# Two rows per bn_stats by an interleaved read, and table rows gathered two groups ahead, in a two-layer graph network kernel

## The chip, the cores and the metric

One core of a Trainium2 chip runs the whole kernel. The metric is the device time of one execution, in microseconds (us), as the median of several runs of the same program; less is better. Engines are named as in the profile: PE (TensorE), DVE (VectorE), ACT (ScalarE), POOL (GpSimd), SP (SyncE, which issues most DMAs).

## What is computed

A graph of 50000 nodes with 128 features and 25000 edges (`src`, `dst`, sorted by `dst`), two layers, each followed by a residual sum and a layer norm:

```python
deg = maximum(segment_sum(ones(dst.shape), dst, 50000), 1.0)
norm = deg ** (-0.5)
# layer 1
agg = segment_sum(x[src] * norm[src], dst, 50000) * norm
x = layernorm(x + tanh(agg @ W.T + b))
# layer 2
msg_in = concatenate([x[src], x[dst], edge_attr_64])
m = (silu(msg_in @ w1 + b1) @ w2 + b2) * sigmoid(msg_in @ wg + bg)
agg = segment_sum(m, dst, 50000) / deg
x = layernorm(x + silu(concatenate([x, agg]) @ wu + bu))
```

`layernorm(z)` is (z - mean(z)) / sqrt(var(z) + 1e-5) over the 128 features of a row.

## The kernel before, in words

**Tiling.** Edges are laid out in 200 tiles of 128 slots (126 of them edges), four tiles to a group, 50 groups (G). Nodes come in groups of 512 rows, two to a pair: 49 pairs of 1024 rows, which DVE sees as `[128, 8, 128]` (PT = 8 rows per partition). An edge group is `[128, 4, 128]` (GT = 4).

**Stages.** A prologue builds indices, degree histograms and a table `node_tab` per node in DRAM. While it runs, POOL gathers `x[src]` for all 50 groups (200 indirect DMAs, L1204), and SP stores the result as `src_feat`. The first layer then runs in 62 steps (`step_b(s)`, L543, s from 0). Step s works on edge group g = s - 9 (E0 = 9), so the first nine steps hold nodes alone. The second layer is a separate loop over the 50 groups, after the first has ended, because it gathers rows of `x1_tab` that the first layer stores.

**One step of the first layer, on DVE.** All work of DVE is in one hand-written order. A normalisation batch of up to 28 columns of statistics (4 of an edge group, 8 or 16 of pairs whose first norm is due, 8 or 16 of pairs whose second norm is due) runs as a chain of tiny dependent instructions (`norm_batch_b`, L511): sums of the statistics (L518 to L524), an inverse square root by three Newton steps (`inv_sqrt`, L257 to L262), and the shift (L541). `Chain.link` waits for each link, and calls `beside(i)` between issue and wait, which puts one piece of large work there: the four carries of group g - 1 (L493), the residual of group g - 2 (L499), the first sum of a new pair (L403) and its eight statistics (L409), or, in a step with no new pair, the four edge statistics (L504). After the batch come: the edge statistics, where a pair was started; the weights of group g, from the table rows that POOL gathered (L465, L466), and the one-hot selection matrix (L476); then the second sum of the pair started two steps ago (L416) and its eight statistics (L421). Most steps of the edge loop start one new pair (38 of them do), and in the last steps none is left.

**What a statistic is.** `bn_stats` writes six numbers per partition: count, mean and sum of squared deviations of the elements at even places, and the same three of those at odd places. The kernel before calls it on one row of 128, and joins the two halves in L518 to L524.

**POOL.** In the edge loop POOL issues eight indirect DMAs per group, of 128 rows each: four of table rows (`tabs` from `node_tab`, for `edge_weights(g)`, used in step g + 9), then four of target rows (`bxd` from `x` at `idx_dst`, for `residual_b(g)`, used in step g + 11). Its own queue order is the order of the code. Before the table rows of group g it waits until the weights of group g - 4 are done (NTAB = 4 buffers), before the target rows of group g until group g - 7 has been stored (NXD = 7). In the second layer it issues four gathers of `x1_tab` and four scatters into the output per group, the scatters nine groups late.

**The others.** PE does the segment sums of a group (L908), transposes of normalised nodes (L815), the dense products (L889, L899). ACT does the norms (L703 first norm, L725 second norm, L731 edges), the copies out of PSUM (L713) and the activation functions (L719, L739). ACT waits for the shift of the step's batch before its norms. SP loads node pairs, key rows and source rows and stores results, in a written order.

**The second layer on DVE.** `stats` (L588) takes the four statistics of a group, and for every second group `norm_batch` (L669) runs `sums` (L593) and the inverse root, with nothing beside them.

Of the kernel before, what the change touches and what calls it, by code (L numbers as in the profile page):

```python
# [18 lines left out]
def gnn_kernel(nc, x, src, dst, edge_t, W, b, w1, b1, w2, b2, wg, bg, wu, bu, out):  # L19
    P = 128  # L20
    N, D = x.shape
# [3 lines left out]
    GT = 4  # L25
# [36 lines left out]
    with ctx:  # L62
# [109 lines left out]
        st_b = sb("st_b", [P, NC, 6])  # L172
        tmp_b = sb("tmp_b", [P, 4, NC])
# [41 lines left out]
        class Norm:  # L215
            def __init__(self, name, n):
                self.st = sb(name + "_st", [P, n, 6])
                self.tmp = sb(name + "_tmp", [P, 4, n])
                self.mean, self.var, self.mhalf = (sb(name + t, [P, n]) for t in ("_mean", "_var", "_mhalf"))
# [21 lines left out]
        block = ctx.enter_context(nc.Block())  # L241

# [23 lines left out]
        def _(v):  # L266
# [151 lines left out]
            def second_stat(k, at, t):  # L418
                if t == 0:
                    v.wait_ge(sN["z2"], k + 1)  # L420
                ins = nc.vector.bn_stats(st_b[:, SECOND + at * PT + t, :], nh[k % NH][:, t, :])  # L421
                if t == PT - 1:
# [3 lines left out]
            def first_two(i):  # L426
                if i in (0, 10):
                    first_sum(i // 10)
                elif i < 20:
                    for t in range(PT):  # L430
                        if t == (i % 10) - 1:
                            first_stat(i // 10, i // 10, t)
# [68 lines left out]
            def statistic_b(g, t):  # L501
                if t == 0:
                    v.wait_ge(sB["z"], g + 1)
                ins = nc.vector.bn_stats(st_b[:, t, :], bxd[:, g % NXD, t, :])  # L504
                if t == GT - 1:
# [5 lines left out]
            def norm_batch_b(s, beside):  # L511
# [4 lines left out]
                rstd, st, tmp = rstd_b[q][:, lo:hi], st_b[:, lo:hi, :], tmp_b  # L516
# [771 lines left out]
```

## Time and profile before

| | us |
|---|---|
| median of 3 runs (1418.36 to 1418.48) | 1418.37 |
| the profiled execution | 1416.62 |
| its span, first to last instruction | 1414.9 |
| busy PE / DVE / ACT / POOL | 970.5 / 1124.3 / 715.6 / 1035.0 |
| edge loop of the first layer, from the first edge weights to the last edge norm | 287.39 to 849.34 |
| second layer, from its first transposes to near the end of its products | 867.37 to 1376.56 |

The profiled execution lies 1.75 us under the median, and 1.7 us around its span. Times in the rows are us from the start of the span. "Busy" is the time in which an engine executed something; waiting for a semaphore is idle time, shown in square brackets behind an instruction in a timeline with what ended it ("issue" where the profile shows nothing that was waited for). Listed durations of consecutive instructions on DVE overlap, so the distance from start to start, and not the duration, is what an instruction costs in a row of others. A timeline row with "x8" stands for eight instructions, and its time is that of all.

### The profile page before, as it was taken

To read this page: it belongs to the slowest core of one execution; us is meant where nothing else is said; L and a number is where in the kernel's file an instruction comes from. 1 tells how busy PE (TensorE), PEld (TensorE's weight loads), DVE (VectorE), ACT (ScalarE), POOL (GpSimd) and SP (SyncE) were. 2 spreads that over 40 slices of the span, in tenths; PEclk is the share of its full clock that TensorE was granted. 3 is DMA by queue.
4 is the path that set the end of the run, shared out by engine and by line. 5 is a ranking of instruction groups with operands and counts; after the bars stand their busy time and mean duration, and the time that the engine had idled before them with its cause. 6 is when DMAs were issued, how large, how long until landed. Compare 5 with 4: busy or idle time off the path is not lost. (4 is left out here: it accounts for less than half of the span.)

```text
span 1414.9 us, 22141 instructions
## 1 busy us (share of the span) xinstructions
PE 970.5 (69%) x5915; PEld 779.6 (55%) x5915; DVE 1124.3 (79%) x4820; ACT 715.6 (51%) x1633; POOL 1035.0 (73%) x1011
## 2 busy tenths in 40 slices
PE   4474421457655656666656435999999999999991
PEld 1121421456645645655545334787878878787870
DVE  9999723789999999999999662777777787778772
ACT  0000542768978988969969521234343434343341
POOL 6777777777777777777777746367777777777745
PEclk8566665667878777778868656999999999999995
DMA  5533367777778778787887726455554545454520
GB/s 139 147 103 102 100 183 235 216 242 231 235 243 252 229 240 253 235 258 232 248 255 205 198 52 181 129 155 167 155 168 153 174 149 178 149 175 152 166 73 30
DMA packets 224170, 254.34 MB, mean 180 GB/s; under 512 B 33314, under 2 KB 138623, under 8 KB 224046
## 3 DMA queue, kind: packets, MB, share of 16 engines
q1 hardware_dynamic: 192046, 203.24, 46.2%
q0 software_dynamic: 32000, 49.69, 12.8%
q8 instruction: 48, 0.79, 0.2%
q14 instruction: 76, 0.62, 0.1%
HBM read 164.59 MB, written 91.23 MB: 181 GB/s over the span
## 5 line engine op out<-in xcount | busy, mean ns | idle before, releaser
L1204 POOL DMA_INDIRECT room<-in_x_dram,idx_dst x200 | 219.6, 1098 | 61.0 <-issue 60.6
L1204 POOL DMA_INDIRECT room<-x_tab,idx_x x200 | 192.2, 961 | 97.7 <-issue 59.1
L1204 POOL DMA_INDIRECT tabs<-node_tab,idx_src x200 | 218.0, 1090 | 61.0 <-issue 58.8
L1251 POOL DMA_INDIRECT out_dram<-room,idx_out x200 | 198.9, 995 | 86.3 <-issue 60.2
L703 ACT ACTIVATE room<-room,shift_b,rstd_b 128x128 f32<-128x128 f32 x392 | 155.9, 482 | 200.1 <-DVE shift_b L541 200.0
L1204 POOL DMA_INDIRECT room<-in_x_dram,idx_src x200 | 203.7, 1019 | 68.4 <-issue 60.7
L815 PE MATMUL bank<-ident,room 128*128 128x128 f32 x800 | 146.0, 338 | 120.0 <-ACT room L703 91.1
L908 PE MATMUL bank<-room 128*128 128x128 f32 x400 | 85.4, 381 | 180.4 <-issue 174.3
L815 PEld LDWEIGHTS bank<-ident,room 128*128 128x128 f32 x800 | 122.2, 178 | 129.7 <-ACT room L703 92.7
L908 PEld LDWEIGHTS bank<-room 128*128 128x128 f32 x400 | 73.6, 275 | 189.6 <-issue 184.6
L725 ACT ACTIVATE room<-room,shift_b,rstd_b 128x128 f32<-128x128 f32 x392 | 155.6, 485 | 0.0
L633 DVE SCALAR_TENSOR_TENSOR room<-room,bank 128x128 f32<-128x128 f32 x200 | 69.5, 347 | 97.1 <-PE bank L980 87.6
L889 PEld LDWEIGHTS bank<-wux,room 128*128 128x128 f32 x784 | 131.5, 237 | 7.0
L889 PE MATMUL bank<-wux,room 128*128 128x128 f32 x784 | 127.2, 316 | 0.0
L868 PE MATMUL bank<-bias,onesb 128*128 128x512 bf16 x198 | 88.9, 449 | 47.4 <-DVE room L493 29.8
L409 DVE BATCH_NORM_STATS2 st_b<-room 128x6 f32<-128x128 f32 x392 | 109.2, 284 | 0.0
L403 DVE TENSOR_TENSOR room<-room,plain_h 128x1024 f32<-128x1024 f32 x49 | 59.6, 1217 | 51.4 <-DMA room<-in_x_dram 51.4
L773 ACT ACTIVATE room<-bank,b1c 128x512 f32<-128x512 f32 x50 | 34.4, 687 | 109.9 <-PE bank L953 109.9
L820 PE MATMUL bank<-hot_hi,hot_lo 126*128 126x391 f16 x200 | 64.2, 466 | 35.8 <-DVE hot_hi L316 35.7
L493 DVE SCALAR_TENSOR_TENSOR room<-room,bank 128x128 f32<-128x128 f32 x200 | 69.0, 345 | 19.7 <-PE bank L908 19.1
L731 ACT ACTIVATE room<-room,shift_b,rstd_b 128x128 f32<-128x128 f32 x200 | 81.9, 483 | 5.2 <-DVE shift_b L541 5.1
L793 ACT ACTIVATE room<-room,shift_d,rstd_d 128x128 f32<-128x128 f32 x200 | 81.6, 482 | 2.3 <-DVE shift_d L675 2.3
(216 smaller groups left out, 2565.1 us busy)
## 6 DMA issues: line engine op xcount, KB each, us to landing
x_tab<-room SPq DMA_DIRECT2D x147, 256.0 KB, 5.6
room<-key_rows SPq DMA_DIRECT2D x100, 256.0 KB, 5.8
room<-first_rows SPq DMA_DIRECT2D x100, 256.0 KB, 6.0
room<-in_x_dram SPq DMA_DIRECT2D x97, 256.0 KB, 4.4
out_dram<-room SPq DMA_DIRECT2D x97, 256.0 KB, 2.9
src_feat<-room SPq DMA_DIRECT2D x50, 256.0 KB, 2.4
room<-src_feat SPq DMA_DIRECT2D x50, 256.0 KB, 6.4
room<-x_tab SPq DMA_DIRECT2D x50, 256.0 KB, 2.8
```

What stands on the lines that cost most here:

```text
L409: ins = nc.vector.bn_stats(st_b[:, FIRST + at * PT + t, :], nx[k % NX][:, t, :])
L633: nc.vector.scalar_tensor_tensor(daT[:, u, t * P:(t + 1) * P], dind[:, g % CKEY, t * P:(t + 1) * P], before_it, bank[6][:, t * P:(t + 1) * ...
L703: ins = nc.scalar.activation(nx[k % NX][:, t, :], nx[k % NX][:, t, :], ACT.Identity, bias=shift_b[q][:, c:c + 1], scale=rstd_b[q][:, c:c + 1])
L725: ins = nc.scalar.activation(nh[k % NH][:, t, :], nh[k % NH][:, t, :], ACT.Identity, bias=shift_b[q][:, c:c + 1], scale=rstd_b[q][:, c:c + 1])
L731: ins = nc.scalar.activation(bxd[:, g % NXD, t, :], bxd[:, g % NXD, t, :], ACT.Identity, bias=shift_b[q][:, t:t + 1], scale=rstd_b[q][:, t ...
L793: ins = nc.scalar.activation(dout[:, g % NOUT, t, :], dz[:, g % NZ, t, :], ACT.Identity, bias=shift_d[b % 2][:, at + t:at + t + 1], scale= ...
L815: return nc.tensor.transpose(dest, src_, ident[0:parts, 0:parts])
L868: return mm(dest, onesb[:, :], bias3[:, n, :].unsqueeze(1).to_broadcast([P, GT, D]), start=True, stop=False)
L889: ins = mm(bank[2 + w][:, tile_at(t)], nx1T[:, h % NT, tile_at(t)], wux[:, :], start=False, stop=t == GT - 1)
L908: ins = mm(bank[4 + 2 * (g % 2)][:, tile_at(t)], bxs[:, g % NXS, t, :], bS[:, g % 2, t, :], start=t == 0, stop=t == GT - 1)
L1204: nc.gpsimd.indirect_dma_start(dest, None, table, bass.IndirectOffsetOnAxis(ap=idx[:, at:at + 1], axis=0)).then_inc(s_done, 16)
L1251: nc.gpsimd.indirect_dma_start(out[:, :], bass.IndirectOffsetOnAxis(ap=idx_out[:, at:at + 1], axis=0), dout[:, g % NOUT, t, :], None, boun ...
```

## The change

Three things change. A helper `row_stats` calls `bn_stats` once on two neighbouring rows, with the access pattern turned so that it reads element 0 of row t, element 0 of row t + 1, element 1 of row t, and so on; "even" is then one row and "odd" the other, and the six numbers are three for each. So `st_b` has three columns per row, mean and sum of squared deviations are read off directly, and the joining instructions go. The places of the work beside the chain are renumbered for the shorter chain. And POOL gathers the table rows of groups 0 and 1 first, then table rows of group g + 2 ahead of the target rows of group g.

```diff
-        st_b = sb("st_b", [P, NC, 6])
-        tmp_b = sb("tmp_b", [P, 4, NC])
+        st_b = sb("st_b", [P, NC, 3])
+        tmp_b = sb("tmp_b", [P, NC])
...
+        def row_stats(dest, at, z, t):
+            return nc.vector.bn_stats(dest[:, at + t:at + t + 2, :].rearrange("p t c -> p (t c)"), z[:, t:t + 2, :].rearrange("p t d -> p d t"))
...
-                ins = nc.vector.bn_stats(st_b[:, FIRST + at * PT + t, :], nx[k % NX][:, t, :])
-                if t == PT - 1:
+                ins = row_stats(st_b, FIRST + at * PT, nx[k % NX], t)
+                if t == PT - 2:
...
-                ins = nc.vector.bn_stats(st_b[:, SECOND + at * PT + t, :], nh[k % NH][:, t, :])
+                ins = row_stats(st_b, SECOND + at * PT, nh[k % NH], t)
...
-                ins = nc.vector.bn_stats(st_b[:, t, :], bxd[:, g % NXD, t, :])
+                ins = row_stats(st_b, 0, bxd[:, g % NXD, :, :], t)
...
-                nc.vector.tensor_tensor(tmp[:, 0, lo:hi], st[:, :, 1], st[:, :, 4], ALU.add)
-                nc.vector.tensor_tensor(tmp[:, 1, lo:hi], st[:, :, 1], st[:, :, 4], ALU.subtract)
-                chain.link(nc.vector.tensor_tensor(tmp[:, 2, lo:hi], st[:, :, 2], st[:, :, 5], ALU.add), beside, 0)
-                nc.vector.tensor_scalar(mean_b[:, lo:hi], tmp[:, 0, lo:hi], 0.5, None, ALU.mult)
-                chain.link(nc.vector.scalar_tensor_tensor(tmp[:, 3, lo:hi], tmp[:, 1, lo:hi], D / 4.0, tmp[:, 1, lo:hi], ALU.mult, ALU.mult), beside, 1)
-                chain.link(nc.vector.tensor_tensor(tmp[:, 3, lo:hi], tmp[:, 3, lo:hi], tmp[:, 2, lo:hi], ALU.add), beside, 2)
-                chain.link(nc.vector.tensor_scalar(var_b[:, lo:hi], tmp[:, 3, lo:hi], 1.0 / D, EPS, ALU.mult, ALU.add), beside, 3)
+                chain.link(nc.vector.tensor_scalar(var_b[:, lo:hi], st[:, :, 2], 1.0 / D, EPS, ALU.mult, ALU.add), beside, 0)
+                nc.vector.tensor_scalar(mean_b[:, lo:hi], st[:, :, 1], -1.0, None, ALU.mult)
...
-                inv_sqrt(chain, rstd, var_b[:, lo:hi], mhalf_b[:, lo:hi], tmp[:, 0, lo:hi], beside, 4)
+                inv_sqrt(chain, rstd, var_b[:, lo:hi], mhalf_b[:, lo:hi], tmp, beside, 1)
...
-                    if 7 <= i < 7 + PT:
-                        if now:
-                            first_stat(now[0], 0, i - 7)
-                        elif i < 7 + GT and 0 <= g - 2 < G:
-                            statistic_b(g - 2, i - 7)
+                    if 7 <= i < 7 + PT // 2 and now:
+                        first_stat(now[0], 0, 2 * (i - 7))
+                    if i in ((7, 8) if not now else (11,)) and 0 <= g - 2 < G:
+                        for t in (2 * (i - 7),) if not now else range(0, GT, 2):
+                            statistic_b(g - 2, t)
...
             def stats(nm, at, z, n):
-                for t in range(n):
-                    ins = nc.vector.bn_stats(nm.st[:, at + t, :], z[:, t, :])
+                for t in range(0, n, 2):
+                    ins = row_stats(nm.st, at, z, t)
                 return ins
...
+            def sums(nm, lo, hi):
+                chain.link(nc.vector.tensor_scalar(nm.var[:, lo:hi], nm.st[:, lo:hi, 2], 1.0 / D, EPS, ALU.mult, ALU.add))
+                inv_sqrt(chain, nm.rstd[:, lo:hi], nm.var[:, lo:hi], nm.mhalf[:, lo:hi], nm.tmp[:, lo:hi])
...
-            for g in range(G):
+            def gather_tabs(g):
                 u = g % NTAB
                 if g >= NTAB:
                     pool.wait_ge(sB["w"], g - NTAB + 1)
                 for t in range(GT):
                     gather(tabs[:, u, t, :], node_tab[:, :], idx_src, g, t, sB_tab[u])
+
+            def gather_xd(g):
                 u = g % NXD
                 if g >= NXD:
                     pool.wait_ge(sB_st[u], 16 * (g // NXD))
                 for t in range(GT):
                     gather(bxd[:, u, t, :], x[:, :], idx_dst, g, t, sB_xd[u])
+
+            AHEAD = 2
+            for g in range(AHEAD):
+                gather_tabs(g)
+            for g in range(G):
+                if g + AHEAD < G:
+                    gather_tabs(g + AHEAD)
+                gather_xd(g)
```

## Rows read from the trace of the kernel before

**Rows 1.** The stages by window (from:to, us; busy time and count per engine).
```profile
core 0: us, PE busy (x) PEld busy (x) DVE busy (x) ACT busy (x) POOL busy (x), PEclk, DMA share, GB/s
287.39:781.33 493.94, 302.43 (x1771) 274.06 (x1770) 471.38 (x2228) 412.34 (x993) 387.26 (x351) 0.78 0.78 240
781.33:832.14 50.81, 20.89 (x85) 17.76 (x85) 33.26 (x185) 19.41 (x47) 38.93 (x40) 0.54 0.53 146
832.14:849.34 17.20, 4.36 (x17) 3.71 (x17) 12.58 (x80) 5.42 (x13) 2.17 (x3) 0.50 0.20 50
867.37:1376.56 509.19, 508.49 (x3510) 406.76 (x3511) 378.56 (x1365) 191.21 (x377) 356.73 (x365) 1.00 0.50 153
```

**Rows 2.** Timeline of DVE in one step (start us, us, engine, line, operation).
```profile
562.21 1.64 DVE L421 BATCH_NORM_STATS2 st_b<-room 128x6 f32<-128x128 f32 x8
563.88 0.21 DVE L518 TENSOR_TENSOR tmp_b<-st_b 128x28 f32<-128x28 f32 x1
...
564.36 0.18 DVE L521 TENSOR_SCALAR mean_b<-tmp_b 128x28 f32<-128x28 f32 x1
564.45 0.18 DVE L522 SCALAR_TENSOR_TENSOR tmp_b<-tmp_b 128x28 f32<-128x28 f32 x1
...
566.11 0.68 DVE L499 TENSOR_TENSOR room<-room 128x512 f32<-128x512 f32 x1
...
566.81 1.22 DVE L403 TENSOR_TENSOR room<-room,plain_h 128x1024 f32<-128x1024 f32 x1
...
572.50 1.22 DVE L416 TENSOR_TENSOR room<-room 128x1024 f32<-128x1024 f32 x1
```

**Rows 3.** The same step by window.
```profile
562.21:573.76 11.55, 8.25 (x50) 7.61 (x49) 11.35 (x54) 10.43 (x26) 9.11 (x9) 0.78 0.80 248
```

**Rows 4.** Timeline of POOL and DVE around the gathers.
```profile
275.70 0.94 POOL L1204 DMA_INDIRECT tabs<-node_tab,idx_src  x1 [0.30 <-issue]
...
346.70 1.22 DVE L416 TENSOR_TENSOR room<-room 128x1024 f32<-128x1024 f32 x1
...
347.14 1.60 POOL L1204 DMA_INDIRECT tabs<-node_tab,idx_src  x1 [0.30 <-issue]
...
833.98 0.94 POOL L1204 DMA_INDIRECT room<-in_x_dram,idx_dst  x1 [0.30 <-issue]
```

**Rows 5.** Who waited for whom, DVE, 287 to 836 us.
```profile
DVE idx_x L465 <- DMA tabs<-node_tab,idx_src: 9.8, 5, 3.4
```

**Rows 6.** Timeline of DVE at the end of the edge loop.
```profile
832.14 0.28 DVE L465 CAST idx_x<-tabs 128x4 int32<-128x4 f32 x1 [3.40 <-DMA tabs<-node_tab,idx_src]
...
841.50 0.69 DVE L499 TENSOR_TENSOR room<-room 128x512 f32<-128x512 f32 x1
```

**Rows 7.** Groups of DVE instructions by shape, 150 to 850 us.
```profile
L518 DVE TENSOR_TENSOR tmp_b<-st_b 128x28 f32<-128x28 f32 x38 | 7.9, 208 | 1.3
...
L523 DVE TENSOR_TENSOR tmp_b<-tmp_b 128x28 f32<-128x28 f32 x38 | 6.8, 180 | 0.0
...
L518 DVE TENSOR_TENSOR tmp_b<-st_b 128x4 f32<-128x4 f32 x7 | 1.1, 159 | 0.0
L523 DVE TENSOR_TENSOR tmp_b<-tmp_b 128x4 f32<-128x4 f32 x7 | 1.1, 158 | 0.1
```

**Rows 8.** Groups of statistics on DVE, 287.39 to 832.14 us.
```profile
L409 DVE BATCH_NORM_STATS2 st_b<-room 128x6 f32<-128x128 f32 x304 | 85.0, 284 | 0.0
...
L421 DVE BATCH_NORM_STATS2 st_b<-room 128x6 f32<-128x128 f32 x320 | 65.8, 278 | 1.4
...
L504 DVE BATCH_NORM_STATS2 st_b<-room 128x6 f32<-128x128 f32 x192 | 44.2, 277 | 0.0
```

**Rows 9.** Timeline: last target gather of group 24, its first reader; landing time.
```profile
555.33 1.97 POOL L1204 DMA_INDIRECT room<-in_x_dram,idx_dst  x1 [0.30 <-issue]
...
577.85 0.69 DVE L499 TENSOR_TENSOR room<-room 128x512 f32<-128x512 f32 x1
...
room<-in_x_dram,idx_dst POOLq DMA_INDIRECT x200, 3.6
```

More of the change, by code:

```diff
@@ L216, in __init__ @@
             def __init__(self, name, n):
-                self.st = sb(name + "_st", [P, n, 6])
-                self.tmp = sb(name + "_tmp", [P, 4, n])
-                self.mean, self.var, self.mhalf = (sb(name + t, [P, n]) for t in ("_mean", "_var", "_mhalf"))
+                self.st = sb(name + "_st", [P, n, 3])
+                self.tmp, self.var, self.mhalf = (sb(name + t, [P, n]) for t in ("_tmp", "_var", "_mhalf"))
         cxs, cxd = view(1, CXS, "groups"), view(1, CXD, "groups")
@@ L420, in second_stat @@
                     v.wait_ge(sN["z2"], k + 1)
-                ins = nc.vector.bn_stats(st_b[:, SECOND + at * PT + t, :], nh[k % NH][:, t, :])
-                if t == PT - 1:
+                ins = row_stats(st_b, SECOND + at * PT, nh[k % NH], t)
+                if t == PT - 2:
                     ins.then_inc(s_stat, 1)
@@ L428, in first_two @@
                     first_sum(i // 10)
[L429 to L432, printed above, removed]
+                elif 1 <= i % 10 <= PT // 2:
+                    first_stat(i // 10, i // 10, 2 * (i % 10 - 1))
             v.wait_ge(s_pe0, 5)
@@ L503, in statistic_b @@
                     v.wait_ge(sB["z"], g + 1)
-                ins = nc.vector.bn_stats(st_b[:, t, :], bxd[:, g % NXD, t, :])
-                if t == GT - 1:
+                ins = row_stats(st_b, 0, bxd[:, g % NXD, :, :], t)
+                if t == GT - 2:
                     ins.then_inc(s_stat, 1)
@@ L537, in norm_batch_b @@
                     chain.link(nc.vector.tensor_tensor(rstd_b[q][:, 0:GT], rstd_b[q][:, 0:GT], settled[:, g * GT:(g + 1) * GT],
-                                                       ALU.mult), beside, 14)
+                                                       ALU.mult), beside, 11)
                 else:
-                    beside(14)
-                nc.vector.scalar_tensor_tensor(shift_b[q][:, lo:hi], mean_b[:, lo:hi], -1.0, rstd, ALU.mult, ALU.mult).then_inc(s_norm, 1)
+                    beside(11)
+                nc.vector.tensor_tensor(shift_b[q][:, lo:hi], mean_b[:, lo:hi], rstd, ALU.mult).then_inc(s_norm, 1)
             def step_b(s):
@@ L562, in step_b @@
                 else:
-                    for i in range(15):
+                    for i in range(12):
                         beside(i)
-                if 0 <= g - 2 < G and now:
-                    for t in range(GT):
-                        statistic_b(g - 2, t)
                 for k in now[1:]:
                     first_sum(k)
-                    for t in range(PT):
+                    for t in range(0, PT, 2):
                         first_stat(k, 1, t)
@@ L576, in step_b @@
                     second_sum(k)
-                    for t in range(PT):
+                    for t in range(0, PT, 2):
                         second_stat(k, a, t)
@@ L674, in norm_batch @@
                 sums(norm_d, 0, BT)
-                nc.vector.scalar_tensor_tensor(shift_d[b % 2][:, :], norm_d.mean[:, :], -1.0, norm_d.rstd[:, :],
+                nc.vector.scalar_tensor_tensor(shift_d[b % 2][:, :], norm_d.st[:, :, 1], -1.0, norm_d.rstd[:, :],
                                                ALU.mult, ALU.mult).then_inc(sD["norm"], 1)
```

12 lines of the change are left out of this document (1 added, 11 removed).

## The prediction

> **What bounds the kernel now.** I read the stages by window first, since the shares of the whole span mix two layers, then one step of the edge loop instruction by instruction, then who waits for whom at its end. By stage [rows 1] the 509 us from 867.37 to 1376.56 (the second layer) are PE's: 508.49 us busy at granted clock 1.00, the higher of its two levels, with DVE at 74%. Nothing that makes DVE or POOL cheaper moves that stage. The edge loop of the first layer, from the first edge weights at 287.39 us, is DVE's: 471.38 of 493.94 us busy up to 781.33 us. In the 50.81 us after that DVE is busy for 33.26 and waits.
>
> One step [rows 2, 3] runs from one run of eight L421 statistics to the next, 562.21 to 573.76 us. DVE is busy for 11.35 of these 11.55 us, ACT for 10.43 [rows 3], so ACT is the next limit but not yet one. POOL issues its 400 gathers of this loop from 275.70 to 834.92 us, 559.2 us without a pause [rows 4]. Undisturbed ones take 0.94 us and start 1.25 us apart, which would make 500 us. The other 59 us are gathers held up: the one that began at 347.14 us took 1.60 us beside L416, and ended 0.82 us after L416's end. So L403 and L416 (two operands in SBUF, 1.22 us each) hold gathers, 59 us over 78 of them and 50 L499, and DVE and POOL run at nearly one pace. It is DVE's until the table rows come late: L465 waits for them five times, 9.8 us in all [rows 5], the last at 832.14 us [rows 6].
>
> **The change, part by part.**
>
> (1) Half as many bn_stats, each over 256 elements read alternately from two rows 512 bytes apart. A row costs 0.209 us now (eight in 1.67 us, 562.21 to 563.88), 0.205 on the mean with the edge rows. A contiguous read costs 1.05 ns per element (L403's 1024 in 1.22 us against L499's 512 in 0.68 us), so about 0.07 us of the 0.205 is fixed. No instruction of before reads one strided operand of any length, so the price needs bounds. Lower bound: the read is free of any penalty, 0.07 + 0.27 = 0.34 us for two rows instead of 0.41. Upper bound, from the only strided reads in the trace: L518 takes two operands with 24 bytes between elements, and goes from 159 ns for 4 elements to 208 for 28, or 2.04 ns per element; L523, the same operation on contiguous operands, goes from 158 to 180, or 0.92 [rows 7]. Twice the time per element: 0.07 + 0.53 = 0.60 us for two rows. I take 0.60: an element 512 bytes from the last is no nearer than one 24 bytes away, and L518 is the nearest row.
>
> The Trainium skill (SBUF — State Buffer, Specifications) speaks against this part: SBUF is read in lines of 16 bytes, full speed needs at least two hits on a line, and each crossing to another line pays. Here every element crosses. The rule gives no figure; L518 against L523 agrees with it, for two operands. By the rule the sum is the one below; were it wrong for a single operand, it would be rival A's.
>
> Between 287.39 and 832.14 us there are 304 + 320 + 192 = 816 rows of statistics [rows 8]: 816 x 0.205 = 167.3 us now, 408 x 0.60 = 244.8 us after, so 77.5 us more. (At 0.34 us: 28.6 us less.)
>
> (2) Seven small instructions before the inverse root become two. L518 to L520 go (563.88 to 564.36 us, 0.48), and L522 and L523, at 0.1 each like L521 (564.36 to 564.45); the variance must now be awaited right away, 0.1 back, and the two that stay read strided columns, 28 elements at 1 ns more each, 0.05 back. Net 0.53 us less per batch [rows 2], 49 batches: 26.0 us less.
>
> (3) The stats and carries move between other links of the chain, and with new nodes the edge statistics now run before the shift is written. ACT waits for that shift; it comes after 1.2 us of edge statistics, but the chain ahead of it is three links shorter, and ACT has 1.1 us to spare per step [rows 3]. Nothing.
>
> (4) POOL: table rows two groups earlier, target rows eight gathers (10 us) later. No gather more or less, and no pause between them. The target rows of group 24 were issued by 557.3 us and first read by L499 at 577.85, 20.6 us later; they land in 3.6 us [rows 9]. With 10 us less, 7 us remain, while DVE is the slower. New waits: table rows of group g + 2 now want the weights of group g - 2, and target rows queue behind them. When DVE has just done weights h, POOL may issue tables h + 4 and then targets h + 2, which DVE reads four steps later. Costs nothing. In the DVE-bound loop it earns nothing either, but the lateness of the tables at the end goes.
>
> (5) Sum for the loop. Had the tables never been late, DVE would have had the last weights at 832.14 - 9.8 = 822.3 us. With 77.5 more and 26.0 less that is 873.8 us. From there to the end of the loop 17.20 us pass now (832.14 to 849.34, the end of the edge norms [rows 1]); four batches and three groups in them make it 17.2 - 4 x 0.53 + 3 x 0.38 = 16.2, so 890.0. That is 40.7 us over 849.34. Ahead of the loop the last step with nodes alone adds 8 x 0.60 - 16 x 0.205 - 0.53 = 1.0 us; the steps before it wait for loads, which covers them. Without that cover some 5 us more.
>
> (6) The second layer: each of its 50 groups takes 509.2 / 50 = 10.2 us of PE and 378.6 / 50 = 7.6 us of DVE [rows 1]. DVE's part changes by 0.4 us more; nothing, and only with 2.6 us more would the cover be gone. At the very end DVE's last batches stand in front of the last stores: 0.5 us less for the sums, some 0.2 back for the statistics, 0.3 us less.
>
> Sum: 40.7 + 1.0 - 0.3 = 41.4 us. The profiled execution took 1416.62 us, the median of the runs is 1418.37 us; added to the latter it gives 1460.
>
> **The rivals.**
>
> A. The strided read is free: faster. L518's two operands lie in one small tile, and its second nanosecond may come from the two streams meeting; a single one would pay nothing. Against it: L523's two operands lie just as near each other. Then DVE needs 28.6 + 26.0 = 55 us less in 49 steps, 10.4 us for the step of 11.55, and POOL is the bound. A 1.22 us hold on a 1.25 us pace delays by 0.6 us on the mean: 78 of them 47 us, 50 L499 some 9, so 556 instead of 559 us. Here the new order pays: after POOL's last gather only targets are awaited. Now 849.34 - 834.92 = 14.4 us follow; then an estimated 4.5 to L499 of the last group (between the landing and what two thin DVE steps leave over) and 7.84 - 0.6 from there (841.50 [rows 6] to 849.34), 11.7. With 1 us at the end: 1418.4 - 3 - 2.7 - 1 = 1412. If the gathers fall between the holds it is DVE's pace, some 44 us less than POOL's now: 1371.
>
> B. In A, phase turns against it. From L403's end (568.03 us) to L416's end (573.72) are 5.69 us [rows 2], four gathers and 0.69, which is the hold seen. Shorter by some 0.65 us, it lands on 5.0: just above, the hold is near zero, just below it is a full 1.2 us. At 1.2 instead of 0.69, 39 times: 20 us worse, 1432, slower than before although DVE has less to do.
>
> C. Half the penalty, 1.5 times the time per element: 0.47 us for two rows, 191.8 us instead of 167.3 for the loop, which eats (2). DVE keeps its pace: 1415 to 1418. This is the point of decision: above 0.47 us for two rows the change loses, below it POOL decides.
>
> **How the numbers follow.** A measurement of this kernel tells about 0.2% (2.8 us) from no change. Forecast 0.56, A 0.33, B 0.06, C 0.05. Slower: forecast and most of B, 0.60. Faster: A and a little of C, 0.35. The same: the rest of C and a little of B, 0.05. The forecast's own range is 1444 (0.56 us for two rows, 16 us less) to 1474 (0.62, and the steps at the start uncovered). Since A holds a third, the range reaches down into it: 1395 leaves out A's best part, some 0.1, and 1474 about 0.07 above.
>
> **What would show it.** Right: bn_stats of 256 elements 0.6 us apart in the run after L416, steps of about 13 us, DVE without a pause to 870 us, POOL pausing for weights, no wait of L465 for tables, PE's 509 us unchanged. Wrong: 0.34 us apart; then POOL without a pause, L499 waiting for the landing of targets, and an end of the loop near 843 us. Also wrong: a change in the second layer's 10.2 us per group.

## The result, and the profile after

The change makes the kernel 1.1% faster: 1403.71 us median of 4 runs (1399.72 to 1406.27) against 1418.42 (1418.36 to 1419.12, 4 runs), a ratio of 0.9893 with a 95% interval of [0.9867, 0.9918]. The forecast was 1460; rival A, at 1412, came nearest. The profiled execution took 1405.09 us, with a span of 1403.4. In the code after, the first sum is L405 (was L403), the second L418 (was L416), all bn_stats are L243, the variance is L518 and the mean L519; POOL's gathers are L1187.

From the page of the kernel after, the engines and three groups:

```profile
PE 952.1 (68%) x5915; PEld 768.2 (55%) x5915; DVE 1044.8 (74%) x3768; ACT 712.1 (51%) x1633; POOL 1028.8 (73%) x1011
...
L1187 POOL DMA_INDIRECT room<-in_x_dram,idx_dst x200 | 218.0, 1090 | 61.0 <-issue 61.0
...
L1187 POOL DMA_INDIRECT tabs<-node_tab,idx_src x200 | 215.0, 1075 | 60.9 <-issue 60.9
...
L243 DVE BATCH_NORM_STATS2 st_b<-room 128x6 f32<-128x256 f32 x492 | 191.0, 422 | 1.7
```

DVE is busy for 79.5 us less than before, and the time fell by 11.5 (of the profiled executions): DVE has stopped being the bound. POOL's 400 gathers still have nothing before them but their own 0.3 us of issue.

The stages after, by window: to the last edge weights, from there to the end of the edge norms, and a stretch of the second layer as long as that in [rows 1]:

```profile
core 0: us, PE busy (x) PEld busy (x) DVE busy (x) ACT busy (x) POOL busy (x), PEclk, DMA share, GB/s
285.10:823.54 538.44, 321.14 (x1862) 284.69 (x1860) 462.85 (x1759) 427.95 (x1038) 420.33 (x388) 0.78 0.78 234
823.54:839.04 15.50, 4.36 (x17) 3.72 (x17) 10.99 (x62) 7.07 (x17) 4.72 (x5) 0.50 0.29 76
857.50:1366.69 509.19, 508.49 (x3510) 406.85 (x3511) 354.90 (x1133) 191.16 (x377) 355.37 (x365) 1.00 0.51 153
```

The third line answers to the last of [rows 1]: PE's 3510 matmuls take the same 508.49 us at granted clock 1.00, though DVE does 24 us less. So the whole gain lies ahead of the second layer, and in the edge loop DVE now stands idle for 76 of 538 us.

Who waited for whom on DVE, 270 to 840 us:

```profile
DVE room L499 <- DMA room<-in_x_dram,idx_dst: 44.8, 23, 4.5
DVE room L493 <- PE bank L891: 18.4, 11, 2.1
DVE room L405 <- DMA room<-in_x_dram: 3.6, 2, 3.3
```

The wait of L465 for table rows [rows 5] is gone, and L499's wait for target rows, which rival A named, has come.

One step on DVE and POOL, timeline:

```profile
562.46 0.69 DVE L499 TENSOR_TENSOR room<-room 128x512 f32<-128x512 f32 x1 [2.97 <-DMA room<-in_x_dram,idx_dst]
...
563.17 1.22 DVE L405 TENSOR_TENSOR room<-room,plain_h 128x1024 f32<-128x1024 f32 x1
...
563.22 1.98 POOL L1187 DMA_INDIRECT room<-in_x_dram,idx_dst  x1 [0.30 <-issue]
...
564.42 0.43 DVE L243 BATCH_NORM_STATS2 st_b<-room 128x6 f32<-128x256 f32 x1
564.77 0.17 DVE L262 TENSOR_TENSOR tmp_b<-rstd_b 128x28 f32<-128x28 f32 x1
...
568.09 2.16 POOL L1187 DMA_INDIRECT tabs<-node_tab,idx_src  x1 [0.30 <-issue]
...
568.23 1.22 DVE L418 TENSOR_TENSOR room<-room 128x1024 f32<-128x1024 f32 x1
569.48 1.43 DVE L243 BATCH_NORM_STATS2 st_b<-room 128x6 f32<-128x256 f32 x4
570.94 0.18 DVE L518 TENSOR_SCALAR var_b<-st_b 128x28 f32<-128x28 f32 x1
...
578.79 1.22 DVE L418 TENSOR_TENSOR room<-room 128x1024 f32<-128x1024 f32 x1
```

Start to start a two-row bn_stats costs 0.35 us (564.42 to 564.77), not 0.60. A step without a wait is 10.56 us long (L418 from 568.23 to 578.79) where it was 11.55. And the gather that meets L405 or L418 takes 1.98 or 2.16 us in place of 0.94: it ends 0.80 or 0.81 us after the sum has. The bn_stats hold none.

The end of the edge loop, timeline (last target gather; the last group's residual, norms; the first gather of the second layer):

```profile
828.67 0.95 POOL L1187 DMA_INDIRECT room<-in_x_dram,idx_dst  x1 [0.30 <-issue]
...
832.41 0.69 DVE L499 TENSOR_TENSOR room<-room 128x512 f32<-128x512 f32 x1
...
837.39 1.65 ACT L714 ACTIVATE room<-room,shift_b,rstd_b 128x128 f32<-128x128 f32 x4 [0.95 <-DVE shift_b L536]
...
841.60 0.94 POOL L1187 DMA_INDIRECT room<-x_tab,idx_x  x1 [11.98 <-DMA x_tab<-room]
```

**Accounting.** POOL's timeline divides the span: the start of the first gather of the loop, the 400 gathers (how much longer than 0.945 us they took together is "held", pauses for data are "paused"), the distance to the first gather of the second layer, and the rest. I summed the rows of each trace that way (a pause counts beyond the 0.3 us of issue). In every kernel the loop is 499 us plus what is held and paused. The column "start" is of the same kind: POOL issues the 200 gathers of `x[src]` without a pause, in every kernel from 10.9 or 11.0 us on, and what these are held for is 14.7 us before, 14.1 after, 9.5 in e4_split4 and 8.4 in e5_inter. The experiments in the rows are told below.

| kernel | start | loop | held | paused | to next gather | rest | span | median, us |
|---|---|---|---|---|---|---|---|---|
| before | 275.7 | 559.2 | 60.1 | 0 | 16.9 | 563.0 | 1414.9 | 1418.42 |
| after | 275.0 | 554.6 | 55.5 | 0 | 12.0 | 561.8 | 1403.4 | 1403.71 |
| e1_stats_only | 275.9 | 551.8 | 52.7 | 0 | 15.2 | 561.6 | 1404.4 | 1408.47 |
| e2_order_only | 273.3 | 558.2 | 59.2 | 0 | 14.0 | 562.4 | 1408.0 | 1414.57 |
| e4_split4 | 270.4 | 553.2 | 54.1 | 0 | 11.9 | 561.7 | 1397.2 | 1397.91 |
| e5_inter | 269.2 | 530.8 | 31.8 | 0 | 11.8 | 561.3 | 1373.1 | 1374.29 |
| e6_more2 | 276.1 | 543.6 | 44.6 | 0 | 11.8 | 561.3 | 1392.8 | 1397.8 |
| e7_more5 | 275.7 | 561.5 | 62.3 | 0 | 12.1 | 561.5 | 1410.7 | 1411.53 |
| e8_ahead1 | 274.9 | 554.5 | 55.4 | 0 | 11.8 | 561.6 | 1402.8 | 1402.36 |
| e9_inter_before | 270.9 | 545.1 | 31.5 | 14.6 | 35.4 | 564.5 | 1415.9 | 1415.81 |
| e10_flat | 276.1 | 567.0 | 68.0 | 0 | 11.8 | 561.2 | 1416.1 | 1419.4 |

Before to after: -0.7 (start), -4.6 (loop), -5.0 (16.95 to 11.98, to the next gather), -1.2 (rest), in all the 11.5 us between the profiled executions. The medians lie 14.7 apart: the profiled run of before is 1.8 us under its median, that of after 1.4 above.

### The profile page after: what moved, and what is told of

Read it like the earlier page. It is cut to its first block and busy times, and to the rows that moved or that the text cites. A ratio compares the mean times of both kernels' runs of the same rounds, so it can differ in the third digit from the quotient of the medians.

```text
span 1403.4 us, 21051 instructions
## 1 busy us (share of the span) xinstructions
PE 952.1 (68%) x5915; PEld 768.2 (55%) x5915; DVE 1044.8 (74%) x3768; ACT 712.1 (51%) x1633; POOL 1028.8 (73%) x1011
## 5 line engine op out<-in xcount | busy, mean ns | idle before, releaser
L1187 POOL DMA_INDIRECT room<-in_x_dram,idx_dst x200 | 218.0, 1090 | 61.0 <-issue 61.0
L1187 POOL DMA_INDIRECT room<-x_tab,idx_x x200 | 191.8, 959 | 93.1 <-issue 59.1
L1187 POOL DMA_INDIRECT tabs<-node_tab,idx_src x200 | 215.0, 1075 | 60.9 <-issue 60.9
L1187 POOL DMA_INDIRECT room<-in_x_dram,idx_src x200 | 203.1, 1016 | 68.3 <-issue 60.7
L798 PE MATMUL bank<-ident,room 128*128 128x128 f32 x800 | 142.0, 329 | 126.4 <-ACT room L686 96.8
L243 DVE BATCH_NORM_STATS2 st_b<-room 128x6 f32<-128x256 f32 x492 | 191.0, 422 | 1.7
L798 PEld LDWEIGHTS bank<-ident,room 128*128 128x128 f32 x800 | 116.0, 172 | 139.3 <-ACT room L686 102.5
L405 DVE TENSOR_TENSOR room<-room,plain_h 128x1024 f32<-128x1024 f32 x49 | 59.8, 1221 | 57.3 <-DMA room<-in_x_dram 57.3
L714 ACT ACTIVATE room<-room,shift_b,rstd_b 128x128 f32<-128x128 f32 x200 | 82.0, 483 | 19.3 <-DVE shift_b L536 19.3
L803 PE MATMUL bank<-hot_hi,hot_lo 126*128 126x391 f16 x200 | 49.3, 376 | 51.5 <-DVE hot_hi L318 51.4
L762 ACT ACTIVATE room<-bank 128x512 f32<-128x512 f32 x50 | 29.9, 597 | 104.3 <-PE bank L945 104.3
```

The lines of the kernel that those rows point to most:

```text
L243: return nc.vector.bn_stats(dest[:, at + t:at + t + 2, :].rearrange("p t c -> p (t c)"), z[:, t:t + 2, :].rearrange("p t d -> p d t"))
L714: ins = nc.scalar.activation(bxd[:, g % NXD, t, :], bxd[:, g % NXD, t, :], ACT.Identity, bias=shift_b[q][:, t:t + 1], scale=rstd_b[q][:, t ...
L798: return nc.tensor.transpose(dest, src_, ident[0:parts, 0:parts])
L1187: nc.gpsimd.indirect_dma_start(dest, None, table, bass.IndirectOffsetOnAxis(ap=idx[:, at:at + 1], axis=0)).then_inc(s_done, 16)
```

## The experiments

The kernel before, run beside them, took 1418.26 us (1413.67 to 1419.87, 13 runs) with e1 to e4, 1417.16 (1414.99 to 1417.88, 9 runs) with e5 to e8 and 1417.2 (1414.47 to 1421.44, 19 runs) with e9 and e10.

### e1_stats_only: the new statistics, POOL's old order

```diff
-            def gather_tabs(g):
+            for g in range(G):
...
-            def gather_xd(g):
...
-            AHEAD = 2
-            for g in range(AHEAD):
-                gather_tabs(g)
-            for g in range(G):
-                if g + AHEAD < G:
-                    gather_tabs(g + AHEAD)
-                gather_xd(g)
```

> The changed kernel with POOL's old order (table rows and target rows of a group in turn). Theory P (DVE is released by the cheaper statistics, POOL's 400 gathers then set the pace, and the new order only shortens what follows the last gather): bn_stats 0.34 us apart, POOL's gathers without a pause in about 555 us as in the changed kernel, L465 waiting for table rows in most steps, and the old 16 to 17 us between POOL's last gather of the loop and its next one instead of 12.0. So 1408 us, 4 to 5 us over the changed kernel. Rival O (the order is what gained, since target rows come late otherwise): nearly the time of before, 1415 to 1418 us. Rival N (the order is worth nothing): 1404 us.

1408.47 us (1406.19 to 1410.52), ratio 0.994 [0.9922, 0.9958]. Waits of DVE, 287 to 840 us:

```profile
DVE idx_x L465 <- DMA tabs<-node_tab,idx_src: 43.8, 24, 3.6
```

So more than half of the gain is the statistics' alone (9.8 us of some 14.7, by the medians). DVE waits here too, as long as after the full change, but for table rows instead of target rows: POOL sets the pace, and the order decides only what DVE waits for. The order shows where the loop ends: 15.2 us to the next gather here, 12.0 after. Of that the profiled spans show just 1.0 us (1404.4 and 1403.4), because 2.8 us less were held in this loop; the medians are 4.8 apart.

### e2_order_only: POOL's new order, the old statistics

```diff
+            AHEAD = 2
+            for g in range(AHEAD):
+                gather_tabs(g)
             for g in range(G):
...
+                if g + AHEAD < G:
+                    gather_tabs(g + AHEAD)
+                gather_xd(g)
```

> The kernel before with POOL's new order. Theory P: DVE keeps its pace of 11.55 us per step to 770 us as before, only the 9.8 us of waits for table rows at the end go; but then the target rows of the last group are what is awaited, at about 838.5 us, and 7.8 us follow to the last edge norm. So 3 us less than before, 1415.5 us. Rival O: 1404 to 1408 us. Rival N: 1418 us.

1414.57 us (1409.76 to 1417.31, 10 runs), ratio 0.9981 [0.9968, 0.9994]. Waits of DVE, same stretch:

```profile
DVE room L493 <- PE bank L908: 19.2, 11, 2.1
DVE room L499 <- DMA room<-in_x_dram,idx_dst: 4.8, 4, 1.9
```

The 9.8 us of waits for tables [rows 5] are gone, and a little of them comes back at L499. Target rows ten microseconds later cost nothing else. The distance to the next gather falls from 16.9 to 14.0 us; that is the order's worth. (The profiled run, 1409.76 us, is the fastest of the ten; 2.4 us of its shorter span are an earlier start of the loop.)

### e3_probe: what a strided read costs, by itself

The kernel after, with rows of five DVE instructions over 256 elements behind its last shift; one run, 1406.08 us. `flat` is contiguous, `turned` is the two-row pattern of the change, `every6` is the 24-byte pattern of the old L518.

```diff
+            for n in range(5):
+                ins = nc.vector.bn_stats(probe_st[:, n, :], flat[:, 0:256])
+            chain.link(ins)
+            for n in range(5):
+                ins = nc.vector.bn_stats(probe_st[:, n, :], turned)
...
+                ins = nc.vector.tensor_tensor(probe[:, n, :], every6[:, :, 1], every6[:, :, 4], ALU.add)
...
+                ins = nc.vector.tensor_tensor(probe[:, n, :], every6[:, :, 1], flat[:, 0:256], ALU.add)
...
+                ins = nc.vector.tensor_scalar(probe[:, n, :], every6[:, :, 1], 1.0, None, ALU.mult)
```

> The changed kernel with nine rows of five DVE instructions each at the end of DVE's work, 256 elements out of one tile, read contiguous, from two rows in turn (512 bytes), with 24 bytes between elements, and with 8 bytes. Start-to-start times are what is wanted. If a strided operand costs twice per element only when there are two such operands (theory 2S): bn_stats 0.34 us both ways, tensor_scalar the same strided as contiguous, tensor_tensor 0.34 contiguous, 0.60 with two strided operands, 0.34 with one strided and one contiguous. If the penalty belongs to tensor_tensor's strided operand as such (theory 1S): 0.60 with one strided operand also, and tensor_scalar strided slower than contiguous too. If the 2 ns of L518 are an artefact of short instructions (theory A): 0.34 everywhere.

DVE's timeline; each line is one row of five:

```profile
1378.32 1.72 DVE L685 BATCH_NORM_STATS2 probe_st<-rows 128x6 f32<-128x256 f32 x5
1380.08 1.75 DVE L688 BATCH_NORM_STATS2 probe_st<-rows 128x6 f32<-128x256 f32 x5
1381.86 1.77 DVE L691 SCALAR_TENSOR_TENSOR probe<-rows 128x256 f32<-128x256 f32 x5
1383.66 2.68 DVE L694 SCALAR_TENSOR_TENSOR probe<-rows 128x256 f32<-128x256 f32 x5
1386.38 2.68 DVE L697 TENSOR_TENSOR probe<-rows 128x256 f32<-128x256 f32 x5
1389.09 2.65 DVE L700 TENSOR_TENSOR probe<-rows,ones 128x256 f32<-128x256 f32 x5
1391.78 2.65 DVE L703 TENSOR_TENSOR probe<-rows 128x256 f32<-128x256 f32 x5
1394.46 1.76 DVE L706 TENSOR_TENSOR probe<-rows 128x256 f32<-128x256 f32 x5
1396.26 1.57 DVE L709 TENSOR_SCALAR probe<-rows 128x256 f32<-128x256 f32 x5
1397.86 1.15 DVE L712 TENSOR_SCALAR probe<-rows 128x256 f32<-128x256 f32 x5
```

In order: bn_stats contiguous (L685) and of two rows in turn (L688) cost the same, 1.72 and 1.75 us for five. With two operands from SBUF, both contiguous (L691, L706) takes 1.77 and 1.76; as soon as one of them is strided, whether both have 24 bytes (L694, L697), one 24 and one 8 (L700), or one 24 and the other is contiguous (L703), it is 2.65 to 2.68. A single operand with 24 bytes (L709) takes 1.57, less than a contiguous pair; it only misses the faster rate of a contiguous tensor_scalar (L712, 1.15). So the 2.04 ns per element of [rows 7] belong to an instruction with two SBUF operands of which one is strided, and not to a strided read. Of the expectation's theories, 2S had bn_stats right but held a strided operand beside a contiguous one to be free; 1S had that pair and the slower tensor_scalar right and says nothing of bn_stats; A, the same for all, is refuted. The 0.60 us said for a strided pair is 0.53.

### e4_split4: each sum in four pieces, back to back

```diff
-                nc.vector.tensor_tensor(nh[k % NH], nx[k % NX], nh[k % NH], ALU.add).then_inc(sN["z2"], 1)
+                for a in range(0, PT, 2):
+                    ins = nc.vector.tensor_tensor(nh[k % NH][:, a:a + 2, :], nx[k % NX][:, a:a + 2, :],
+                                                  nh[k % NH][:, a:a + 2, :], ALU.add)
+                ins.then_inc(sN["z2"], 1)
```

(and the same for the first sum)

> The changed kernel with the first and the second sum of a pair (1024 elements with two SBUF operands each) cut into four instructions of 256 elements. Theory P with holds by the length of one instruction: a gather waits for 0.3 us at most instead of 1.2, the 400 gathers take 515 to 530 us instead of 555; DVE pays 6 x 0.07 = 0.4 us more per step and becomes the bound again at about 11.0 us per step. So 10 to 15 us less: 1389 to 1394 us. Rival L (a gather is held until DVE has a gap or an instruction without two SBUF operands, so four short ones hold as long as one): no gain, 1404 us or up to 6 us more.

1397.91 us (1394.8 to 1399.42), ratio 0.9855 [0.9833, 0.9876]. Timeline around one second sum:

```profile
571.90 2.38 POOL L1192 DMA_INDIRECT tabs<-node_tab,idx_src  x1 [0.30 <-issue]
...
572.04 1.43 DVE L421 TENSOR_TENSOR room<-room 128x256 f32<-128x256 f32 x4
```

This gather is not let in between the pieces: it is held to 0.81 us after the fourth. For the second sums of the loop that is the usual case: of the gathers that began before the end of the third piece and were held by more than 0.1 us, 31 waited for the fourth piece and 3 for the first. It is not so for the first sums, where nine such gathers waited for the first or the second piece and none for a later one:

```profile
521.67 1.42 DVE L406 TENSOR_TENSOR room<-room,plain_h 128x256 f32<-128x256 f32 x4
522.17 1.07 POOL L1192 DMA_INDIRECT room<-in_x_dram,idx_dst  x1 [0.30 <-issue]
```

The pieces start 0.35 us apart, so the second ends at about 522.4 us, and the gather at 523.24, before the fourth could have let it go. Held time in the loop, by what ended 0.81 us before the gather: 3.7 us by first sums (after: 13.1), 32.3 by second sums (31.1), 12.6 by the residual (8.6), 4.9 the rest (2.2). So cutting the first sums did save holds, and the residual gave them back; the whole, 54.1 us, is as good as after's 55.5. Why the two sums differ no run shows. What stands before them differs: four one-hot instructions (L476 in after) directly ahead of a second sum, and not ahead of a first.

The gain over after comes from ahead of the loop, which begins 4.6 us earlier; that was not what any expectation had said. It is held time too: the 200 gathers of `x[src]` are held for 9.5 us instead of 14.1.

### e5_inter: the pieces with a bn_stats between them

```diff
+            def second_piece(k, a):
+                nc.vector.tensor_tensor(nh[k % NH][:, a:a + 2, :], nx[k % NX][:, a:a + 2, :],
+                                        nh[k % NH][:, a:a + 2, :], ALU.add).then_inc(sN["z2"], 1)
...
             def second_stat(k, at, t):
-                if t == 0:
-                    v.wait_ge(sN["z2"], k + 1)
+                v.wait_ge(sN["z2"], PT // 2 * k + t // 2 + 1)
                 ins = row_stats(st_b, SECOND + at * PT, nh[k % NH], t)
+                if t + 4 < PT:
+                    second_piece(k, t + 4)
```

(second_sum issues pieces 0 and 2; the first sum likewise)

> The changed kernel with the first and second sum of a pair cut into four instructions of 256 elements, and bn_stats instructions (one SBUF operand) put between them, so that at most two of the pieces stand back to back. Theory G (a gather that comes while DVE runs an instruction with two SBUF operands gets in at the first instruction without two of them; e4 kept the pieces back to back, so it kept the holds): the holds of a pair fall from 1.2 us to 0.3 to 0.5 us, the 400 gathers take 520 to 530 us instead of 554, DVE at 10.95 us per step becomes the bound in part, and 20 to 30 us go: 1372 to 1384 us. Rival S (what holds gathers is the sum of DVE's time with two SBUF operands, wherever it stands): gathers in 550 to 555 us as in e4, 1398 to 1404 us.

1374.29 us (1372.11 to 1375.69, 5 runs), ratio 0.9698 [0.9684, 0.9711]: better than both kernels. Timeline, DVE and POOL:

```profile
562.12 0.76 DVE L427 TENSOR_TENSOR room<-room 128x256 f32<-128x256 f32 x2
562.18 1.52 POOL L1198 DMA_INDIRECT room<-in_x_dram,idx_dst  x1 [0.30 <-issue]
562.79 0.43 DVE L243 BATCH_NORM_STATS2 st_b<-room 128x6 f32<-128x256 f32 x1
563.13 0.41 DVE L427 TENSOR_TENSOR room<-room 128x256 f32<-128x256 f32 x1
563.46 0.43 DVE L243 BATCH_NORM_STATS2 st_b<-room 128x6 f32<-128x256 f32 x1
563.80 0.41 DVE L427 TENSOR_TENSOR room<-room 128x256 f32<-128x256 f32 x1
...
564.00 1.03 POOL L1198 DMA_INDIRECT room<-in_x_dram,idx_dst  x1 [0.30 <-issue]
```

The same 1024 elements now hold the gather for 0.57 us and the next one for 0.08, not for 1.2. Held time over the loop falls from 55.5 to 31.8 us. Of the 30.3 us of span against after, 23.8 are the loop and 5.8 its earlier start, where the gathers of `x[src]` are held for 8.4 us instead of 14.1. In the loop the second sums' share falls from 31.1 to 18.2 us, the first sums' from 13.1 to 6.0, the residual's from 8.6 to 4.3.

### e6_more2 and e7_more5: DVE given more to do

The kernel after with 2 (or 5) more bn_stats of one row ahead of each second sum, their results unused: 0.40 (1.03) us per edge step.

```diff
+                if 0 <= g < G:
+                    for n_ in range(2):
+                        nc.vector.bn_stats(probe_st[:, n_, :], plain_h[:, :])
                 for a, k in enumerate(late):
                     second_sum(k)
```

> The changed kernel with two more bn_stats of one row (0.41 us in all, into a scratch tile) in each of the 50 edge steps. Theory P (POOL sets the pace of the loop, DVE has about 1 us of slack in a step): under 5 us more, 1403 to 1408 us, less waiting of L499 for target rows. Rival D (DVE is still the bound): 20 us more, 1424 us.

> The same with five more bn_stats (1.03 us per edge step, which brings DVE's step back to 11.6 us). Theory P: DVE and POOL meet again, and what is left of the gain is the shorter end of the loop, as with the order alone (e2): 1412 to 1418 us. Rival D: 51 us more, 1455 us.

e6: 1397.8 us (1394.58 to 1400.28), ratio 0.9872 [0.9857, 0.9887]. e7: 1411.53 us (1409.32 to 1413.62), ratio 0.996 [0.9945, 0.9976]. With 50 steps, 20 us more work on DVE did not cost 20 us: the kernel is not slower than after, if anything faster, with 44.6 us held instead of 55.5, and the residual (L499 in after, L500 here) waits 17.9 us instead of 44.8. The expectation, 1403 to 1408 us, had no such gain. With 51 us more the span is 7.3 us longer than after's, and 6.8 us more are held; POOL has no pause there either, and the residual still waits for target rows, 15.4 us. DVE has slack; but the held time moves with where its sums fall, which "DVE has slack" alone doesn't say.

### e8_ahead1: table rows one group ahead instead of two

```diff
-            AHEAD = 2
+            AHEAD = 1
```

> The changed kernel with table rows one group ahead instead of two. Theory P: after the last gather of target rows DVE has one step more to do than with two, but this fits almost into the landing: 12 to 13.5 us from POOL's last gather of the loop to its next instead of 12.0, 1404 to 1406 us. Rival H (every group ahead saves its half of 4.4 us): 1406 us and 14.2 us there.

1402.36 us (1399.58 to 1404.49), ratio 0.9892 [0.9876, 0.9907], as after the change. DVE waits 14.1 us for tables (12 times) and 27.4 for targets; the sum is near after's 44.8, and the distance to the next gather is 11.8. One group ahead is enough. The time came out some 2 us below what was expected.

### e9_inter_before: the pieces of e5 in the kernel before

As e5, with the bn_stats of single rows: after the stats of rows t and t + 1 comes the piece of rows t + 4 and t + 5.

```diff
                 ins = nc.vector.bn_stats(st_b[:, SECOND + at * PT + t, :], nh[k % NH][:, t, :])
+                if t % 2 and t + 3 < PT:
+                    second_piece(k, t + 3)
```

> The kernel before (one-row statistics, old gather order) with the pieces of e5: first and second sum of a pair in four instructions of 256 elements with bn_stats between. Theory P: before the change DVE sets the pace, so shorter holds of POOL buy nothing but an earlier table row at the end, while DVE pays 6 x 0.07 = 0.4 us more per step with nodes: POOL pauses for the weights or runs ahead, and the time is 5 to 15 us over before, 1423 to 1433 us. Rival Q (the holds were the bound already): as much gain as in e5, 1390 us or less.

1415.81 us (1413.31 to 1418.1, 10 runs), ratio 0.9988 [0.9977, 0.9998]. Waits of POOL, 270 to 853 us:

```profile
POOL room L1217 <- DMA x_tab<-room: 53.0, 11, 35.4
```

POOL is freed just as in e5 (31.5 us held) and gains nothing: it pauses ten times, 17.6 us with the issue in them (53.0 - 35.4), then 35.4 us at the end, and its next gather begins at 851.4 us, where before began it at 851.9. Before the change DVE is the bound and POOL's time is not worth anything; after it, the same edit is worth 2%. The expectation was too high. DVE no longer waits for tables (9.8 us [rows 5]), which may be what pays for its additional instructions; no run separates the two.

### e10_flat: the two rows read one after the other

`row_stats` reads its 256 elements in the order in which they lie. What changes in the computation: the two sets of three numbers are then those of the even and odd elements of both rows together.

```diff
-            return nc.vector.bn_stats(dest[:, at + t:at + t + 2, :].rearrange("p t c -> p (t c)"), z[:, t:t + 2, :].rearrange("p t d -> p d t"))
+            return nc.vector.bn_stats(dest[:, at + t:at + t + 2, :].rearrange("p t c -> p (t c)"), z[:, t:t + 2, :].rearrange("p t d -> p (t d)"))
```

> The changed kernel with bn_stats reading the same 256 elements in their order in memory instead of from two rows in turn; so mean and deviation of the norms are of the even and the odd elements of both rows, not of each row. Theory F (an interleaved read costs bn_stats nothing, as in e3): bn_stats 0.34 us apart, time within 4 us of the changed kernel, 1400 to 1407 us. Rival (some part of the changed kernel's loop is still paid to the read): bn_stats nearer together and 10 us or more less.

1419.4 us (1416.49 to 1426.29, 10 runs), ratio 1.0026 [1.001, 1.0043]. Neither theory had that: without any stride the kernel is as slow as before the change. Timeline:

```profile
561.65 2.16 POOL L1187 DMA_INDIRECT room<-in_x_dram,idx_dst  x1 [0.30 <-issue]
561.79 1.21 DVE L418 TENSOR_TENSOR room<-room 128x1024 f32<-128x1024 f32 x1
563.04 1.41 DVE L243 BATCH_NORM_STATS2 st_b<-room 128x6 f32<-128x256 f32 x4
...
569.86 0.69 DVE L499 TENSOR_TENSOR room<-room 128x512 f32<-128x512 f32 x1 [3.22 <-DMA room<-in_x_dram,idx_dst]
```

The bn_stats are hardly cheaper (1.41 us for four instead of 1.43), but held time is 68.0 us instead of 55.5. I took from the timelines, for each of the 34 steps with both sums, the distance from the end of the first sum to the end of the second, and by how much the gather at the second was longer than 0.945 us:

| kernel | distance, us (median) | over 5.0 | held at the second sum, us |
|---|---|---|---|
| e10_flat | 5.03 | 0.03 | 1.0 to 1.2 in 33 of 34, mean 1.19 |
| after | 5.07 | 0.07 | 1.0 to 1.2 in 21 of 34, else 0.1 but for one; mean 0.79 |
| e6_more2 | 5.45 | 0.45 | mostly 0.3 to 0.5, mean 0.37 |
| before | 5.70 | 0.70 | 0.6 to 0.7 in 32 of 34, mean 0.67 |
| e7_more5 | 6.03 | 1.03 | mean 0.89 |

The rows give a rule for a hold. A gather that starts 0.03 us or more into one of the sums (L405, L418, L499) ends 0.81 us after the sum's end, or takes its own 0.94 us if that is longer. Before: 347.14 us lies in L416 (346.70 to 347.92), and the gather ends at 348.74 [rows 4]. Where the sum begins after the gather has started, the kinds differ. Of the first sums and L499 that did so by up to 0.15 us, none of 76 held the gather. Of the second sums 84 of 85 did, as that at 561.79 us above, 0.14 us after the gather at 561.65, and none that began 0.23 us after or later. In all 85 cases L476 stands directly before the second sum; whether it takes part no run tests. Worked out so for before, after, e1, e2, e6, e7, e8 and e10, in which the sums are whole, the rule comes within 0.15 us of the length of 399 or 400 of the 400 gathers of the loop. Its limits were read off the same traces, so this describes them and does not test the rule; for the pieces of e4_split4 and e5_inter, taken one by one, it misses 34 and 38 of the 400.

By this rule the first sum sets POOL's phase. The held gather ends 0.81 us after the sum, the next starts at 1.11 us, and the third one after that sum starts 3.61 us after its end, or up to 0.1 us later where the gather before it is longer (1.02 or 1.03 us in after, 1.00 in e10_flat; it ends as the L476 instructions begin, and why it is longer is open). The second sum begins 1.22 us short of the distance:

- At 5.03, in e10_flat, it begins at 3.81, 0.13 us after the third gather: a full hold.
- At 5.07, in after, it begins at 3.85. If the gather in between was longer, the third starts 0.13 us before the sum, a full hold; if not, 0.24 us before, and it goes free, and the fourth meets only the sum's end, 0.07 us. Both sorts have the same distances, 5.05 to 5.08, so the distance alone does not decide.
- From there the hold grows with the distance: 0.37 at 5.45, 0.67 at 5.70.

The kernel after stands on the edge. Between e10 and after, 34 x (1.19 - 0.79) = 13.6 us, against 12.5 us of held time between them. It is rival B's mechanism.

## Why the prediction was wrong

**Step (1), the price of the two-row read, failed.** I set it at 0.60 us by L518, the nearest strided row, and it is 0.35, the lower bound of the step (0.34). The flaw is in "L518 is the nearest row": it was nearest in its stride, but it has two operands in SBUF, and bn_stats has one. Rival A said just that ("its second nanosecond may come from the two streams meeting"), and e3_probe shows it, with one correction: two streams alone cost nothing (1.76 us for five), two with a stride in one of them do (2.65). The argument against A, that L523's two operands lie just as near each other, was no argument, since L523 has two streams without a stride. 408 reads at 0.25 us each are the 102 us by which DVE's work in the loop was overestimated; that put the bound on the wrong engine. The rule of the Trainium skill (SBUF — State Buffer, Specifications) about crossings between 16-byte lines does not agree with e3_probe for one operand, where every element is on another line: 1.75 us against 1.72. With two, where one is strided, the trace shows such a cost.

**Step (2), the shorter chain,** had the right order. An unwaited step is 0.99 us shorter (11.55 to 10.56): the forecast's terms at the free price were 28.6 / 49 = 0.58 for the statistics and 0.53 for the chain, 1.1 in all.

**Step (3)** held in its price, but ACT waits for the shift twice as long as before, 47.8 us in all instead of 23.7. Between 287 and 840 us the edge norms (L731 before, L714 after) waited:

```profile
ACT room L731 <- DVE shift_b L541: 1.1, 2, 0.5
ACT room L714 <- DVE shift_b L536: 19.3, 9, 3.5
```

The first norms' waits for it rose from 22.6 to 28.5 us. Nothing of it is seen in the time: DVE waits for ACT just once in the loop, 2.1 us at L418, and POOL never pauses.

**Step (4)** held for both halves: e2_order_only shows 0.19% faster, POOL without a pause, 4.8 us of new waits at L499. I had called the order free, and its gain the lateness at the end; that is where it lies. That two groups ahead are needed isn't shown: e8_ahead1 does as well with one.

**Step (5), the sum for the loop,** fell with (1). Its other half, that DVE would keep the pace, is refuted by the 44.8 us of waits at L499, and by e6_more2 and e7_more5. **Step (6)** held: 508.49 us of PE in 509.19, as in [rows 1].

**Rival A** had the mechanism: bn_stats 0.34 us apart, POOL without a pause, L499 waiting for landings, the edge norms done at 839.0 us (said: near 843). Its sizes: 3 us said for the loop, 4.6 measured. That is partly luck: it took a mean hold of 0.6 us for each sum, and what is held moves with the phase, from 44.6 us in e6_more2 to 68.0 in e10_flat. For the tail from the last gather's end it said 14.4 to 11.7; it is 829.62 to 839.04 = 9.4, because the last L499 comes 2.8 us after that end, not 4.5, and 6.6 us follow it, not 7.2. The remainder is 0.7 at the start, 1.2 at the end (said 1), and the 3.2 us by which the profiled runs lie otherwise to their medians. A's floor of 1371, "if the gathers fall between the holds", is near to what e5_inter reaches (1374) by letting them in.

**Rival B** was not a case of its own but part of A: in after 21 of 34 steps pay the full hold, and e10_flat, where 33 do, is the loss that B described, 1419 where it said 1432. I had put the edge at 5.00 us; the hold is full at 5.03 and mixed at 5.07. That after's own runs spread over 6.5 us where those of before spread over 0.8 beside them is no sign of an edge: the 13 and the 19 later runs of before spread over 6.2 and 7.0 us.

On POOL and DVE: the gathers are held by L405, L418 and L499, each with two operands in SBUF, and not by bn_stats with one. The Trainium skill (GPSIMD Engine Reference, 1. Specifications) names contention of GpSimd's SBUF interfaces with DVE instructions that have two SBUF inputs, and the traces agree: 2.16 us beside L418, 0.94 beside the bn_stats. That the pieces of a second sum, back to back, mostly hold as one, and those of a first sum do not, does not follow from it; e4_split4 shows it.

## What to carry to other kernels

Before a slow row of the trace prices a new instruction, match the number of its SBUF operands, not only its stride; if no row matches, the two bounds deserve even chances when they put different engines in front. Once the other engine is the bound, price its holds: where two-operand DVE instructions run beside a stream of indirect DMAs, cut them and put single-operand instructions between the pieces (1404 to 1374 us here), and do that only where that stream is the bound (nothing gained in e9_inter_before). And with two periodic streams that block each other, a few hundredths of a microsecond can be worth 1%: look at how the hold is distributed over the steps, not at its mean.

## What the runs showed of the hardware that was not expected

- A DVE instruction with one fp32 operand pays nothing for a stride of 512 bytes (bn_stats, 256 elements: 0.35 us both ways). With two SBUF operands and a stride in just one it takes 0.53 us instead of 0.35.
- A gather that starts 0.03 us or more into a two-operand sum of 512 or 1024 elements ends 0.81 us after it. Of the sums that began up to 0.15 us after the gather, second sums still held it (84 of 85), first sums and L499 did not (0 of 76); a sum that began 0.23 us after it or later cost it nothing.
- Two-operand DVE instructions that follow each other directly can hold a gather as one: four of 256 elements held one to 2.38 us, and 31 of 34 held gathers at second sums waited for the fourth. At first sums cut in the same way none of nine did. With single-operand instructions of 0.34 us between, the second sums' holds fell from 31.1 to 18.2 us.
- Adding 0.40 us of work to DVE's every step did not make the kernel slower than after, if anything faster (ratios 0.9872 and 0.9893, whose intervals overlap), and sums nearer to each other by 0.04 us made it 1.3% slower (1.0026 against 0.9893).
